# Set-up weights loaded by column groups, condition's sections as rows, parameters turned on TensorE, and another order of the first turn

### Which function is being tuned?

```python
mod = (_silu(L0_c) @ L0_wmod).reshape(L0_c.shape[0], 6, 1, -1)      # (2,512) @ (512, 6*512)
sa, ca, ga, sb, cb, gb = (mod[:, i] for i in range(6))
ga = (2 * (ga >= 0) - 1) * jnp.maximum(jnp.abs(ga), 0.25)           # the same for gb
h = _layernorm(x) * (1 + ca) + sa
x = x + ga * mixer(h)
h = _layernorm(x) * (1 + cb) + sb
x = x + gb * ffn(h)

def mixer(u):                                                       # W_in: 2320 x 512
    z, xBC, dt_raw = split(u @ W_in.T)                              # 1024, 1280, 16 columns
    dt = softplus(dt_raw + dt_bias)
    xBC = silu(causal_conv(xBC, W_conv) + b_conv)
    y = scan(x, dt * -exp(A_log), B, C) + Dp * x
    y = y * silu(z)
    y = y * rsqrt(mean(y * y) + 1e-05) * norm_w
    return y @ W_out.T
```

### What was edited?

W_in comes in six groups of columns, in the order in which the projections use them, and each group has a semaphore of its own, so that a projection waits for its group. The small parameters are fetched as rows by ScalarE's queue, and TensorE turns them into columns in turn 0. A section of the modulation is a product with the condition stationary and the weights moving (two rows of 512); ScalarE reads the rows from PSUM and TensorE turns them into columns. W_out is scaled with the norm's weight by ScalarE, in the same instruction that rounds its upper half, and the low half is taken by VectorE with one fused operation; ScalarE reads the gate's rows from PSUM. The order of turn 0 on TensorE, VectorE and ScalarE is new. Lines of the old code that are only replaced are left out here, since they stand above.

```diff
 class Setup:
...
+    ROWS = 3
...
+        KD = T.D // P
+        Z, X0 = T.DI - T.ZQ, T.DI + T.H
...
         flat = lambda t: t[:, :, :].rearrange("p a b -> p (a b)")
...
+        block = lambda t, k, n: t[:, 0:k * n].rearrange("p (k n) -> p k n", n=n)
+        self.stage = [(block(flat(A.siluz), KD, T.ZQ + T.H), 0, KD, Z, X0),
+                      (block(flat(A.raw), KD, 5 * P), 0, KD, X0, X0 + 5 * P),
+                      (block(flat(A.xc[1]), KD, 5 * P), 0, KD, X0 + 5 * P, X0 + 10 * P),
+                      (block(A.S[0], 2, 4 * P), 0, 2, 0, 4 * P),
+                      (block(A.S[1], 2, 4 * P), 2, 4, 0, 4 * P),
+                      (block(A.yt, KD, Z - 4 * P), 0, KD, 4 * P, Z)]
+        self.win_in = [sem(f"win_in{i}") for i in range(len(self.stage))]
+        self.wm = [block(flat(t), KD, T.D) for t in (A.L[0], A.L[1], A.L[0], A.L[1], A.Wo, A.xc[1])]
+        self.mod_bank = [A.psum[5 + s % 2][0:2, :] for s in range(6)]
+        self.mod_rows = [flat(A.gT)[0:2, :], A.XD[0:2, 0:T.D]]
+        self.cols = [A.psum[7][:, 2 * KD * s:2 * KD * (s + 1)].rearrange("p (k b) -> p k b", b=2) for s in range(6)]
         self.gates = {2: A.gate1c, 5: T.gate2c}
+        self.wo_stage = [A.ob[:], A.xr[:], A.yt[:, 0:T.D], A.yt[:, T.D:2 * T.D]]
+        self.prow, self.wrow = flat(A.Gm)[:, 0:P], A.X[:, 0:4 * P]
+        self.turned = A.psum[4]
+    def load_params(self, act):
+        T, A = self.T, self.A
+        r = 0
+        for src in (T.bconv, T.normw, T.sgate_in, T.sup_in, T.sdown):
+            m = src.shape[0] // P
+            act.dma_start(self.prow[r:r + m, :], src.rearrange("(m p) -> m p", p=P)).then_inc(self.param_in, 16)
+            r += m
+        act.dma_start(self.wrow[0:T.CD // P, :], T.wconv.rearrange("(m p) o k -> m (p o k)", p=P)) \
+            .then_inc(self.param_in, 16)
+        for row, src in ((A.dtb, T.dtb), (A.negA, T.alog), (A.Drow, T.Dp)):
+            act.dma_start(row[:], src.rearrange("(a h) -> a h", a=1).broadcast_to([P, src.shape[0]])) \
+                .then_inc(self.row_in, 16)
     def sync(self, sp, load_x):
...
         w_mod = T.wmod.rearrange("(k p) (s n) -> s p k n", p=P, s=6)
+        w_in = T.winT.rearrange("(k p) n -> p k n", p=P)
         def section(s):
...
+            for half in range(2):
+                k = slice(2 * half, 2 * half + 2)
+                sp.dma_start(self.wm[s][:, k, :], w_mod[s][:, k, :]).then_inc(self.mod_in[s][half], 16)
+        def win(i):
+            buf, k0, k1, n0, n1 = self.stage[i]
+            sp.dma_start(buf, w_in[:, k0:k1, n0:n1]).then_inc(self.win_in[i], 16)
+        with nc.allow_non_contiguous_dma(reason="columns of the condition"):
             sp.dma_start(A.cT[:], T.cT.rearrange("(k p) b -> p k b", p=P)).then_inc(self.c_in, 16)
...
+        section(0)
+        load_x()
+        section(1)
+        for i in range(len(self.stage)):
+            win(i)
+        for s in range(2, 6):
+            if s < 4:
+                sp.wait_ge(self.mod_done, s - 1)
+            elif s == 5:
+                sp.wait_ge(self.win_low, 3)
+            section(s)
+        for k in range(KH):
+            if k == 2:
+                sp.wait_ge(self.win_low, len(self.stage))
+            sp.dma_start(self.wo_stage[k], T.woutT[k * P:(k + 1) * P, :]).then_inc(self.wout_in, 16)
+        sp.wait_ge(self.mod_done, 5)
+        sp.dma_start(A.Wo[:], T.woutT[KH * P:, :].rearrange("(k p) n -> p k n", p=P)).then_inc(self.wout_in, 16)
...
+    def high(self, act, i):
+        buf, k0, k1, n0, n1 = self.stage[i]
+        act.wait_ge(self.win_in[i], 16)
+        self.nc.scalar.activation(self.A.Whi[:, k0:k1, n0:n1], buf, ACT.Copy).then_inc(self.win_high, 1)
+    def low(self, dve, i):
+        A = self.A
+        buf, k0, k1, n0, n1 = self.stage[i]
+        dve.wait_ge(self.win_high, i + 1)
+        self.nc.vector.tensor_tensor(A.Wlo[:, k0:k1, n0:n1], buf, A.Whi[:, k0:k1, n0:n1].bitcast(F32),
+                                     ALU.subtract).then_inc(self.win_low, 1)
+    def read_mod(self, act, s):
+        act.wait_ge(self.mod_done, s + 1)
+        if s >= 2:
+            act.wait_ge(self.cols_done, s - 1)
+        self.nc.scalar.activation(self.mod_rows[s % 2], self.mod_bank[s], ACT.Copy).then_inc(self.mod_read, 1)
     def scalar(self, act, evac_ln):
...
+        nc, A = self.nc, self.A
         act.wait_ge(self.c_in, 16)
         nc.scalar.activation(A.sc[:], A.cT[:], ACT.Silu).then_inc(self.silu_c_done, 1)
...
+        self.load_params(nc.scalar)
+        self.read_mod(act, 0)
+        self.read_mod(act, 1)
+        self.high(act, 0)
+        act.wait_ge(self.cols_read, 2)
+        evac_ln()
+        self.high(act, 1)
...
+    def wout_hi(self, act):
+        A = self.A
+        act.wait_ge(self.wout_in, 16 * (len(self.wo_stage) + 1))
         for k, w in enumerate(self.wo_stage):
...
+            self.nc.scalar.activation(A.Wohi[:, k, :], w, ACT.Identity, scale=A.normw[:, k:k + 1]) \
+                .then_inc(self.wout_high, 1)
+    def wout_scale(self, act):
+        A, KH = self.A, len(self.wo_stage)
+        for k in range(self.T.DI // P - KH):
+            w = A.Wo[:, k, :]
+            self.nc.scalar.activation(w, w, ACT.Identity, scale=A.normw[:, KH + k:KH + k + 1]) \
+                .then_inc(self.wout_scaled, 1)
+    def wout_lo(self, dve):
+        A = self.A
+        for k, w in enumerate(self.wo_stage):
+            dve.wait_ge(self.wout_high, k + 1)
+            self.nc.vector.scalar_tensor_tensor(A.Wolo[:, k, :], w, A.normw[:, k:k + 1],
+                                                A.Wohi[:, k, :].bitcast(F32), ALU.mult, ALU.subtract) \
+                .then_inc(self.wout_low, 1)
+    def read_params(self, dve):
...
+        m, r = T.CD // P, T.params.shape[1]
+        dve.wait_ge(self.param_turned, 1)
+        nc.vector.tensor_copy(T.params[:], self.turned[:, 0:r]).then_inc(self.param_read, 1)
+        nc.vector.tensor_copy(A.wconv[:, :, :].rearrange("p m k -> p k m"),
+                              self.turned[:, r:r + 4 * m].rearrange("p (k m) -> p k m", m=m)) \
+            .then_inc(self.param_read, 1)
+    def vector(self, dve, stats, norm, split_h):
+        stats()
         self.vectors(dve, 0)
...
+        norm()
         self.vectors(dve, 1)
...
+        self.low(dve, 0)
         split_h()
...
+        self.low(dve, 1)
+        self.read_params(dve)
...
+    def spread(self, dve):
         for b in range(2):
...
+            spread_gate(self.nc, dve, self.A.gsp[b], self.A.gate1c[:, :, b], self.spread_done)
...
     def tensor(self, pe, transpose_ln):
         pe.wait_ge(self.silu_c_done, 1)
         self.section(pe, 0)
+        pe.wait_ge(self.const_step, 6)
+        self.turn_cols(pe, 0)
         self.section(pe, 1)
...
         transpose_ln()
...
+        self.turn_cols(pe, 1)
+        pe.wait_ge(self.win_low, 1)
     def section(self, pe, s):
         KD = self.T.D // P
...
+        if s >= 2:
+            pe.wait_ge(self.mod_read, s - 1)
         for k in range(KD):
...
+            if k % 2 == 0:
+                pe.wait_ge(self.mod_in[s][k // 2], 16)
+            mm = self.nc.tensor.matmul(self.mod_bank[s], self.A.sc[:, k, :], self.wm[s][:, k, :],
+                                       start=(k == 0), stop=(k == KD - 1))
+        mm.then_inc(self.mod_done, 1)
+    def turn_cols(self, pe, s):
+        A = self.A
+        pe.wait_ge(self.mod_read, s + 1)
+        if s == 3:
+            pe.wait_ge(self.gate_step, 3)
+        elif s:
+            pe.wait_ge(self.cols_read, min(s, 2) if s < 3 else s - 1)
+        for k in range(self.T.D // P):
+            mm = self.nc.tensor.transpose(self.cols[s][:, k, :], self.mod_rows[s % 2][:, k * P:(k + 1) * P],
+                                          A.ident[0:2, 0:2])
...
+    def turn_params(self, pe):
+        T, A = self.T, self.A
+        m, r = T.CD // P, T.params.shape[1]
+        pe.wait_ge(self.param_in, 16 * 6)
+        self.nc.tensor.transpose(self.turned[:, 0:r], self.prow[0:r, :], A.ident[0:r, 0:r])
+        w = self.wrow[0:m, :].rearrange("m (p k) -> m k p", k=4)
+        for k in range(4):
+            mm = self.nc.tensor.transpose(self.turned[:, r + k * m:r + (k + 1) * m], w[:, k, :], A.ident[0:m, 0:m])
+        mm.then_inc(self.param_turned, 1)
+    def gate_rows(self, pe):
+        A = self.A
...
+            pe.wait_ge(self.mod_read, 5 + b)
+            for k in range(self.T.D // P):
+                mm = self.nc.tensor.matmul(A.psum[5 + b][:, k * P:(k + 1) * P], A.gsp[b][:, k, :], A.ident[:],
+                                           start=True, stop=True)
             mm.then_inc(self.rows_done, 1)
...
             n, b = 0, 0
             evac_zdt(n, b, 0)
+            setup.high(act, 2)
             evac_zdt(n, b, 1)
+            setup.exp_A(act)
+            setup.high(act, 3)
+            setup.high(act, 4)
+            act.wait_ge(setup.param_read, 2)
             evac_tile(n, b, 0)
+            evac_tile(n, b, 1)
             exp_dt(n)
```

(88 more changed lines are left out.)

### Where does the old version spend its time?

The page is one execution under the profiler, slowest core; times in us unless marked ns, Lnnn a source line. Parts: engine busy times, 40 slices in busy tenths (PEclk is TensorE's granted clock), DMA queues, the critical chain, the costliest instruction groups (busy, mean ns, idle before and its releaser), DMA issues.

```text
span 1526.6 us, 23567 instructions
## 1 busy us (share of the span) xinstructions
PE 1476.9 (97%) x8460; PEld 1231.7 (81%) x8460; DVE 1200.0 (79%) x2586; ACT 615.5 (40%) x1222; POOL 314.2 (21%) x344
## 2 busy tenths in 40 slices
PE   4999999999999999999999999999999999999998
PEld 4988878878878878888788788778888888888887
DVE  4679999999999999999999999966665464554632
ACT  3435654654654555556546546522221121121210
POOL 1402222132123122222221221213101101111011
PEclk9779999999999999999999999999999999999999
DMA  7332132122222221221321221452202112012010
GB/s 251 131 104 84 43 125 85 42 96 79 76 98 77 91 84 62 106 84 49 132 84 42 100 82 70 144 188 91 70 7 76 44 39 84 14 70 83 0 56 29
DMA packets 61414, 124.87 MB, mean 82 GB/s; under 512 B 13296, under 2 KB 15984, under 8 KB 56816
## 3 DMA queue, kind: packets, MB, share of 16 engines
q1 hardware_dynamic: 61296, 123.33, 23.4%
HBM read 97.62 MB, written 25.69 MB: 81 GB/s over the span
## 4 chain that ended last, share of the span: by engine, by line
PE 87%; issue 5%; DVE 3%; DMA 1%; POOL 1%; SPq 1%; ACT 1%; POOLq 0%; DVEq 0%; ACTq 0%
PE bank L1257 27%; PE bank L1833 17%; PE bank L1863 8%; PE bank L1352 7%; PE bank L1401 7%; PE bank L1399 5%; PE bank L1342 4%; PE bank L1364 3%; PE bank L1379 2%; PE bank L1324 2%; PE bank L272 1%; PE bank L1247 1%; PE bank L1814 1%; SPq L110 1%; DMA conv_in<-W_inT 1%
## 5 line engine op out<-in xcount | busy, mean ns | idle before, releaser
L887 DVE SCALAR_TENSOR_TENSOR xBC<-conv_in,wconv,xBC 128x256 f32<-128x256 f32 x480 | 228.1, 484 | 12.7 <-ACT xBC L619 1.3
L1668 ACT ACTIVATE silu_gate<-bank,sgate 128x512 f32<-128x512 f32 (+1 forms) x99 | 63.5, 642 | 367.3 <-PE bank L1833 347.9
L1740 DVE SCALAR_TENSOR_TENSOR hidden<-bank,sup,silu_gate 128x512 f32<-128x512 f32 (+1 forms) x99 | 68.3, 690 | 125.3 <-PE bank L1833 124.1
L542 POOL TENSOR_TENSOR X_D<-X,Drow 128x1024 f32<-128x1024 f32 x32 | 70.7, 2209 | 360.7 <-ACT X_D L703 302.7
L1863 PE MATMUL bank<-W_down,hidden_high 128*128 128x512 f32 x374 | 138.9, 390 | 0.0
L1833 PE MATMUL bank<-ff_h_high,W_gate 128*128 128x512 f32 (+1 forms) x352 | 132.1, 379 | 0.0
L1833 PE MATMUL bank<-ff_h_high,W_up 128*128 128x512 f32 (+1 forms) x352 | 130.9, 376 | 0.4 <-DVE hidden L1740 0.4
L1833 PE MATMUL bank<-ff_h_low,W_gate 128*128 128x512 f32 (+1 forms) x352 | 130.9, 376 | 0.0
L1833 PE MATMUL bank<-ff_h_low,W_up 128*128 128x512 f32 (+1 forms) x352 | 130.9, 376 | 0.0
L1257 PE MATMUL bank<-h_high,W_in_high 128*128 128x256 f32 x640 | 130.3, 326 | 0.1
L1863 PE MATMUL bank<-W_down,hidden_low 128*128 128x512 f32 x330 | 128.4, 389 | 0.0
(11 more groups left out here) (181 smaller groups left out, 3366.7 us busy)
## 6 DMA issues: line engine op xcount, KB each, us to landing
decay<-sums_scratch SPq DMA_DIRECT2D x32, 1024.0 KB, 5.2
wq_rows<-wqT SPq DMA_DIRECT2D x33, 256.0 KB, 4.5
widened_scratch<-wq_rows SPq DMA_DIRECT2D x33, 256.0 KB, 2.6
x_tile<-x SPq DMA_DIRECT2D x32, 256.0 KB, 3.2
x_resid<-x SPq DMA_DIRECT2D x32, 256.0 KB, 3.1
x_scratch<-x_resid SPq DMA_DIRECT2D x32, 256.0 KB, 2.0
ff_x_resid<-x_scratch SPq DMA_DIRECT2D x32, 256.0 KB, 4.4
out<-ff_x_resid SPq DMA_DIRECT2D x32, 256.0 KB, 2.0
```

The source lines that it names most:

```text
L542: nc.gpsimd.tensor_tensor(A.XD[:].rearrange("p (h d) -> p h d", h=H), A.X[:].rearrange("p (h d) -> p h d", h=H), A.Drow[:].unsqueeze(2).br ...
L887: nc.vector.scalar_tensor_tensor(A.xc[b][:, m, :], A.raw[:, m, j:j + SC], A.wconv[:, m, j:j + 1], A.xc[b][:, m, :], ALU.mult, ALU.add).the ...
L1668: self.nc.scalar.activation(B.sg[m % 2][:, 0:size], self.gates[m % 2][:, 0:size], ACT.Silu, scale=self.T.sgate[:, m:m + 1]).then_inc(self. ...
L1740: nc.vector.scalar_tensor_tensor(hid, self.ups[m % 2][:, 0:size], self.T.sup[:, m:m + 1], B.sg[m % 2][:, 0:size], ALU.mult, ALU.mult).then ...
```

### What were the times without the change?

| | before |
|---|---|
| time, median of 3 runs | 1528.4 us (1525.9 to 1530.46) |
| profiled execution, its own time | 1528.36 us |
| span of its core | 1526.6 us |
| TensorE (PE) busy over the span | 97% |
| VectorE (DVE) busy over the span | 79% |
| ScalarE (ACT) busy over the span | 40% |

### Did it help?

Change in run time: -1.6%.

| | before | after |
|---|---|---|
| time, median | 1527.57 us (4 runs, 1525.9 to 1530.46) | 1503.52 us (4 runs, 1502.27 to 1503.7) |
| span of the profiled execution | 1526.6 us | 1501.6 us |
| first projection of turn 0 begins | 37.07 us | 20.70 us |
| first projection of turn 1 begins | 99.77 us | 74.07 us |

The ratio is 0.9837, with a 95% interval of 0.9821 to 0.9852. Of the 25.7 us by which turn 1 begins earlier, 25.0 are left at the end of the span: what the first 100 us saved stayed saved.

What follows compares the result with a forecast made beforehand. The prediction took TensorE to set the end of the first 100 us, with no gain behind turn 0. Terms of minus 10, 4, 5 and 5, plus 3 for new waits, gave minus 21: 1507 us, range 1495 to 1519.

Steps and rivals of the forecast that it cites:

- The long wait for W_in: Start-up: TensorE's 13.4 us wait for W_in's last split block falls to about 3 with parameters on another queue; minus 10.
- the starved queue: Start-up transfers: one queue fetches everything, and a single parameter fetched as columns holds it for 5.92 us.
- The two leading sections: Start of TensorE's work: two sections, 13.8 us before, become eight 512-column instructions each, about 4 us with transposes; minus 4.
- The other four sections: Turn 0's remaining modulation sections, 10.35 and 11.14 us before, take about 16 together as rows; minus 5.
- The projections at a higher clock: Projections in the first 100 us: without two-column matmuls or idling ahead, the granted clock is mostly full; minus 5.
- New waits: First 100 us: waits for turned parameters, later groups and ScalarE's reads between matmuls cost 3 us.
- The feared other side: Turn 0: many small TensorE waits, VectorE the limit, clock near half speed; loses all 21 us and 6 more; slower 0.05.

### Why was the prediction right in its time, and where its steps were wrong?

The prediction said 1507 us, a gain of 21 us, all in the first 100 us; measured were 1503.5 us, 24 less than before. That the two lie so close is in part luck: two terms of the sum had nearly the right size for a wrong reason, and one made up for another. The main cause is that TensorE starts and passes turn 0 sooner: turn 0 begins at 20.70 us in place of 37.07, and lasts 53.4 us in place of 62.7. Three parts of the change carry it, by the runs that undid one each: the sections in row form (condition stationary, weights moving) in place of column form (weights stationary, two columns moving) 11.2 us (8.4 to 16.4 in single executions; up to 1.5 of it because that kernel waits longer for its first weights), W_in by column groups 8.6 us, the parameters as rows on another queue 2.9 us. Undone together they cost 19.6 us, and that kernel still lies about 5.5 us (3.4 to 7.8) below the one before. Which of the other parts brings this, the new order or W_out on ScalarE, is not shown.

- **The long wait for W_in was to shrink from 13.4 to about 3 us: minus 10.** Right in size: 3.5 us are left. The prediction put the starved queue first among the reasons, and that was wrong in weight. The queue was indeed starved (0.03 MB between 14 and 19 us), but with the parameters moved alone the old kernel gained only 3.9 us, since VectorE still had to take the four low parts of W_in, some 2.6 us each, ahead of the first projection. With all groups split first the changed kernel again waited 13.5 us for VectorE and lost 8.6 us. The column groups pay because most of the splitting moves behind the start. The 3.5 us that are left end with the split tokens, not with W_in.
- **The two leading sections: minus 4.** Too small. What TensorE does up to its last wait ended at 23.7 us before (37.07 less 13.4) and at 17.2 us after (20.70 less 3.5), so minus 6.5. The first weights are awaited in halves, 5.3 us in place of 6.9. The two sections take 5.83 and 3.52 us, with about 0.7 for turning them into columns and 0.8 of waiting for ScalarE, in place of 13.8. The eight transposes of the tokens behind them take 1.0 us in place of 3.0 with their waits. The prediction took the 13.8 us for work; but two sections in column form take 6.9 us at full clock (3.46 each), and twice that here. This points to half clock there, although the profile reports 1.00 for this stretch.
- **The other four sections: minus 5, for less work.** The size was near (21.5 us became 15.4 with the turning into columns), the reason was wrong, so this is luck. At full clock a section in column form takes 3.46 us, in row form 3.52 and 0.34 more for turning it. What made the old ones long is the clock: the granted clock over the old pairs was 0.66 and 0.61. In two profiled executions with the sections put back as columns, four of them in turn 0 began at full clock. Within or right behind three of these the clock fell to 0.50, which is 1.2 of 2.4 GHz, and a section that began at this clock took 6.62 us; behind the fourth it stayed at 1.00.
- **The projections at a higher clock: minus 5.** The projections of turn 0 gained 2.5 us (31.1 to 28.6) and the gate's rows 1.8 (3.62 to 1.78), 4.4 us together. The evidence was misread. The 217 ns of a z matmul were set against 124 ns of a tile's; but z products are 512 and 256 columns wide and a tile's are 256, and after the change z still takes 179 ns each at clock 1.00 (8.6 us for 48). The clock of 0.58 came from a row of the table that covers 80 to 90 us; over the stretch itself it was 0.81 (below). So z gained 1.8 us only, and the other projections 0.7, since the slow start stayed: their first 72 matmuls took 10.42 us before and 10.72 after, the first 36 of these at 0.76 (below). By luck the gate's rows, which the prediction left out, made up for it. With the sections put back as columns, the price of the clock appears in one execution: 7 us more for the projections of turn 0 (35.6 against 28.6). The stretch of z before, and the first projections after (us, busy us of PE, PEld, DVE, ACT and POOL with counts, PEclk, DMA share, GB/s):

```profile
84.42:94.84 10.42, 10.42 (x50) 8.91 (x51) 8.78 (x36) 2.19 (x5) 0.00 (x0) 0.81 0.39 159
```

```profile
20.70:26.62 5.92, 5.92 (x37) 5.79 (x37) 3.81 (x3) 3.78 (x4) 0.13 (x1) 0.76 1.06 402
```

- **New waits: plus 3.** Too large. Measured: 0.76 us for turning the parameters, 1.2 us more between the last z product and turn 1 (4.9 to 6.1 us, 4.0 of it waiting for ScalarE, whose work there ends with the silu of the last tiles), less an old gap of 0.83, so 1.1 in all. No later group of W_in was waited for.

These sum to minus 16.4 up to the start and minus 9.3 in turn 0, which is the 25.7 us by which turn 1 begins earlier.

The feared other side, TensorE waiting in many small places with VectorE as the limit, did not come: VectorE was busy 18.63 of 20 us from 40 to 60 us and TensorE all 20.

On the clock, the Trainium skill says in "TensorE: Matmul & The Clock Gate", section "What's actually happening", that "the default state is throttled, and activity releases the throttle". The trace agrees in that the first section, behind an idle start, took 5.83 us and the next 3.52; and the column form shows that an engine reported as busy throughout can still fall to 0.50.

On the queue, the Trainium skill's "DMA: Bandwidth & Descriptors", section "Rules for kernel authors", says that a non-contiguous last dimension is lowered to one descriptor per element and should be rearranged. The trace agrees: in the first 80 us packets under 512 B fell from 8336 to 1622. How much time that is worth here only the times tell: 2.9 us by putting the parameters back in the changed kernel, 3.9 by moving them alone in the old one.

### What carries over to other kernels?

Ask of a start-up wait which engine's chain ends it, not only which transfer: an earlier transfer of the parameters and what stood behind them gave 2.9 to 3.9 us, where splitting the work into groups, in the order of use, gave 8.6. Where a small product can be written with the wide operand moving or standing, compare the two at the same clock and then look at the clock in the work behind them; here the narrow form cost no more at full clock, but the clock fell with it and slowed what followed. When matmuls of two stretches are compared, check that they have the same width, and read the clock of the very stretch.

### What did the hardware show unexpectedly?

TensorE's busy share says nothing on its clock: in the kernel with sections as columns it was busy 6.62 of 6.62 us at a granted clock of 0.50, and a projected tile between two sections did not bring the clock back. The form of one small product so decided some 11 us in 1500, and four executions with it scattered by 8 us (1511.95 to 1519.91, with mean clocks of 0.992 down to 0.986), against 1.4 us with the row form. Why the clock fell behind most such sections and not behind all stays open.

The granted clock of the profile reads 1.00 in the first microseconds, while the first section took 5.83 us for the same eight instructions that took 3.52 us later:

```profile
5.34:11.18 5.84, 5.82 (x8) 0.82 (x8) 1.75 (x4) 0.00 (x0) 1.49 (x4) 1.00 0.91 323
12.30:15.83 3.53, 3.53 (x10) 0.60 (x10) 1.08 (x3) 0.00 (x0) 0.00 (x0) 1.00 1.05 407
```

The kernel before shows the same: its two leading sections took 6.9 us each at a reported 1.00, near the 6.62 us of a section at 0.50 and twice the 3.46 at 1.00.

```profile
6.87:20.66 13.79, 13.78 (x64) 13.70 (x64) 4.44 (x7) 2.14 (x1) 0.86 (x3) 1.00 0.79 183
```

So at the start of these kernels the length of a known instruction tells the clock better than this column. That the old leading sections, and a good part of the first one after the change, ran at half speed is inferred from their length and not shown by a clock record.
